# A transformer block on one core: another order of the work in the prologue and at the end, and the value products of the second eight heads in two groups

## The chip, the cores and the metric

The kernel runs on one core of one Trainium2 chip. The metric is the device time of one execution in microseconds, as the median of the runs of one kernel; lower is better. The engines are named as the profile names them: PE (TensorE), DVE (VectorE), ACT (ScalarE), POOL (GpSimd) and SP (SyncE, which here only issues DMAs).

## The reference

The input x has 16 batches of 256 tokens with 256 channels, in float32. One transformer block is computed on it:

```
h   = adaln(x, c, Wss1, bss1)                 # layernorm, scale and shift from silu(c) @ Wss + bss
q, k, v = split(h @ Wqkv + bqkv)              # 16 heads of 16 channels
s   = q k^T / 4 + attn_mask + attn_bias       # padded keys get the lowest float
o   = softmax(s) v
x   = x + o @ Wproj + bproj
h2  = adaln(x, c, Wss2, bss2)
out = x + gelu(h2 @ Wmlp1 + bmlp1) @ Wmlp2 + bmlp2      # exact gelu, Wmlp1 is 256 x 1024
```

## The kernel before

Everything is written by hand: each engine has its own program, and semaphores tie them together. Matrix products are done in three parts, with each operand split into a rounded part and a rest (`_hi`, `_lo`), in `products` (L968 to L976): hi by hi, lo by hi (or hi by lo), and so on, each a matmul of 128 by 256 or smaller.

The work has three stretches.

**The prologue** loads the weights, computes the modulation tables from the condition (`modulation`, L1096, `add_mod_bias`, L734), splits the weights of q, k and v (L521 to L523 on ACT, L358 to L363 on POOL, `split_wv`, L722, on DVE), and makes q and k of batch 0 tile by tile. The heads of q and k are laid out anew by way of DRAM: SP saves them into `qk_parts` (L301) and `load_rows` (L203) brings them back as `stack`, in two halves t=0 and t=1, six DMAs of 128 KB for each; three of each six are issued by SP, three by ACT. Then PE makes v of batch 0, transposes the normalized x of batch 1 (`transpose_x`, L978), makes the bias table (`bias_products`), q of batch 1 (`q_tiles`) and k of batch 1 (`k_tiles(1, job_x)`), in this order, and enters the first batch.

**The attention loop** (`batch`, L1151 on PE) goes over the 16 batches in eight steps s = 0 to 7, one for each pair of heads. Step s of batch b computes the scores of pair s (`scores`, L1013), and transposes the scores of the pair three steps back (`transpose_scores`, L1029). Between them: DVE adds the bias and takes the row maximum (`bias_and_max`, L786, instructions at L793), POOL subtracts it (`shift_unit`, L347, L350), ACT takes the exponential of what was transposed (`exp_unit`, L496, L500), into the probabilities. PE waits in `transpose_scores` for POOL's shift and for ACT's exponential of the pair before, as both PSUM banks of the transposes are then read; in `scores` it waits for DVE's maximum three banks back. Beside that the steps hold the work of neighbouring batches: s=0 the value products of heads 0 to 7 of batch b-1 (`attend(b-1, 0)`, L1044) and a transpose for b-2, s=1 v of b+1, s=2 the projection of b-2, s=3 `transpose_x(b+2)`, s=4 the value products of heads 8 to 15 of b-1 (`attend(b-1, 1)`, 32 matmuls in two groups of four heads), s=5 q of b+2, s=6 `transpose_o(b-1)`, s=7 k of b+2. In step 0 DVE also has `split_k(b+1)` and the statistics of x of batch b+3, for which it waits on that batch's load (`x_loaded`).

**The MLP** goes over the 16 batches again (`mlp_up`, `mlp_down`), its first parts inside the last two attention batches. In between stands an ending in which ACT does the first gelus (`gelu_part`), DVE splits them (`split_gelu`, L851), and PE goes on to `mlp_down(0)`.

Each engine runs its program in order, so what is written behind a wait waits too. That holds for the DMAs of SP, and for those that ACT issues.

Of the kernel before, what the change touches and what calls it, by code (L numbers as in the profile page):

```python
# [36 lines left out]
def build_block(nc, x, attn_bias, cond, attn_mask, key_padding, w_qkv, b_qkv, w_proj, b_proj,  # L37
# [23 lines left out]
    with ExitStack() as ctx:  # L61
# [62 lines left out]
        with nc.sbuf_tensor("more_probs", [P, 8, 2, S], F32) as more_probs:  # L124
# [42 lines left out]
        cond_transposed, siluT_ready, mod_products, mod_sum, mod_ready = (sem(n) for n in (  # L167
            "cond_transposed", "siluT_ready", "mod_products", "mod_sum", "mod_ready"))
# [4 lines left out]
        bias_ready, bq_scaled = sem("bias_ready"), sem("bq_scaled")  # L173
# [38 lines left out]

        def heads_apart(w, c, half):

            return w[:, c, 0:2 * H].rearrange("p (t d h m) -> p t h m d", h=2, m=4, d=D)[:, :, half]
# [7 lines left out]
        def _(sp):  # L223
# [18 lines left out]
            load_x(2)  # L242
            load_x(3)
# [6 lines left out]

            load_w2(0)
# [22 lines left out]
            def load_half(b, t, halves=(0, 1)):  # L274

                for half in halves:
                    load_rows(sp, b, t, half)
# [55 lines left out]
        def _(pool):  # L333
# [23 lines left out]

            rstd(0)  # L358
# [5 lines left out]
            pool.memset(pad_rows[:, 0], 1.0).then_inc(pad_rows_ready, 1)  # L364
            pool.wait_ge(ld_pad, 16)
            pool.tensor_scalar(pad_rows[:, 1], pad_keys[:], PAD_SCORE, None, ALU.mult).then_inc(pad_rows_ready, 1)
            rstd(1)
            for n in range(8):
# [56 lines left out]
        def _(act):  # L425
            act.dma_start(cnd, cond).then_inc(ld_cond, 16)
            for dst, src in ((qk_rows, b_qkv[0:2 * H]), (bias_rows[0:2], b_qkv[2 * H:3 * H]), (bias_rows[2:6], b_ss1),
# [6 lines left out]
            act.dma_start(pad_keys[:], key_padding).then_inc(ld_pad, 16)  # L434
# [857 lines left out]
```

## Time and profile before

| | |
|---|---|
| median of 3 runs | 565.64 us (564.46 to 568.21) |
| the profiled execution | 567.36 us, of which its span from first to last instruction is 565.6 us |
| prologue, to the first scores | 0 to 39.3 us |
| first batch | 39.3 to 64.3 us |
| a batch of the loop | 20.3 us |
| busy share of the span | PE 95%, PE weight load 84%, DVE 75%, POOL 60%, ACT 55% |

The profile is of one execution. Times count from the first instruction. A busy PE isn't PE at its peak: its matmuls are pipelined and at half the clock it is as busy as at full clock, so the granted clock (1.00 is 2.4 GHz, 0.50 is 1.2 GHz) is read beside it. DVE, POOL and ACT have idle time at every place of the loop; whether that matters is seen only from what waits for them at the step in question.

### The profile page before, as it was taken

To read this page: it belongs to the slowest core of one execution; us is meant where nothing else is said; L and a number is where in the kernel's file an instruction comes from. 1 tells how busy PE (TensorE), PEld (TensorE's weight loads), DVE (VectorE), ACT (ScalarE), POOL (GpSimd) and SP (SyncE) were. 2 spreads that over 40 slices of the span, in tenths; PEclk is the share of its full clock that TensorE was granted. 3 is DMA by queue.
4 is the path that set the end of the run, shared out by engine and by line. 5 is a ranking of instruction groups with operands and counts; after the bars stand their busy time and mean duration, and the time that the engine had idled before them with its cause. 6 is when DMAs were issued, how large, how long until landed. Compare 5 with 4: busy or idle time off the path is not lost.

```text
span 565.6 us, 19337 instructions
## 1 busy us (share of the span) xinstructions
PE 535.2 (95%) x6408; PEld 472.8 (84%) x6408; DVE 426.6 (75%) x1638; ACT 313.8 (55%) x661; POOL 340.3 (60%) x347
## 2 busy tenths in 40 slices
PE   3689999999999999999999999998999999999998
PEld 3688777877878878787787887778999999999998
DVE  3537588988998998998989888767666567665753
ACT  4223577776777776777778777663234322343240
POOL 3617699898898898889999888861111211112100
PEclk9866699999999999999999999999999999999999
DMA  8494558869767776877976766000000000000101
GB/s 309 153 158 95 112 105 178 145 113 175 151 103 159 154 114 143 176 119 156 189 159 98 149 132 111 6 2 20 19 19 19 19 31 25 19 19 19 37 20 38
DMA packets 38893, 56.05 MB, mean 99 GB/s; under 512 B 4743, under 2 KB 31693, under 8 KB 38861
## 3 DMA queue, kind: packets, MB, share of 16 engines
q1 hardware_dynamic: 37904, 54.05, 45.9%
q10 hardware_dynamic: 956, 1.61, 1.4%
q8 instruction: 16, 0.26, 0.2%
q14 instruction: 17, 0.13, 0.1%
HBM read 34.63 MB, written 20.99 MB: 98 GB/s over the span
## 4 chain that ended last, share of the span: by engine, by line
PE 89%; DVE 6%; issue 3%; DMA 1%; ACT 0%; DVEq 0%; POOL 0%; ACTq 0%; POOLq 0%
PE trans_ps L1040 11%; PE attn_ps L1056 10%; PE scores_ps L1024 10%; PE job_y L973 6%; PE attn_ps L973 5%; PE attn_ps L975 5%; PE attn_ps L974 5%; PE job_y L974 4%; PE job_y L975 4%; PE scores_ps L973 4%; PE scores_ps L975 4%; PE scores_ps L974 4%; PE job_y L982 3%; PE job_x L973 2%; DVE shifted L793 2%
## 5 line engine op out<-in xcount | busy, mean ns | idle before, releaser
L350 POOL TENSOR_TENSOR shifted<-shifted,row_max 128x512 f32<-128x512 f32 x256 | 260.9, 1046 | 43.3 <-DVE row_max L793 42.9
L793 DVE CUSTOM_DVE_ANT_0 shifted<-scores_ps,bias 128x256 f32<-128x256 f32 x512 | 186.3, 420 | 42.8 <-PE scores_ps L1024 38.9
L1040 PE MATMUL trans_ps<-ident,shifted 64*128 64x64 f32 x2048 | 88.9, 227 | 4.1 <-issue 2.2
L345 POOL TENSOR_TENSOR ln_rs<-ln_ve,minus_half 128x2 f32<-128x2 f32 x32 | 22.5, 702 | 115.7 <-DVE ln_ve L671 115.7
L1040 PEld LDWEIGHTS trans_ps<-ident,shifted 64*128 64x128 f32 x2048 | 80.5, 142 | 10.3 <-issue 9.9
L500 ACT ACTIVATE probs_t<-trans_ps 128x512 f32<-128x512 f32 x128 | 69.5, 597 | 30.0 <-PE trans_ps L1040 28.9
L500 ACT ACTIVATE more_probs<-trans_ps 128x512 f32<-128x512 f32 x128 | 69.7, 600 | 23.9 <-PE trans_ps L1040 23.8
L452 ACT ACTIVATE hT<-job_y,mod 128x256 f32<-128x256 f32 x32 | 16.3, 563 | 104.5 <-PE job_y L982 104.5
L1024 PE MATMUL scores_ps<-stack 49*128 49x256 f32 x512 | 65.9, 334 | 4.4 <-DVE row_max L793 3.7
L973 PE MATMUL attn_ps<-w_hi,gelu_hi 128*128 128x256 f32 x240 | 68.2, 284 | 1.1 <-DVE gelu_lo L861 1.1
L974 PE MATMUL attn_ps<-w_lo,gelu_hi 128*128 128x256 f32 x240 | 67.0, 279 | 0.0
L975 PE MATMUL attn_ps<-w_hi,gelu_lo 128*128 128x256 f32 x240 | 66.9, 279 | 0.0
L1024 PEld LDWEIGHTS scores_ps<-stack 49*128 49x128 f32 x512 | 40.4, 189 | 27.2 <-issue 19.4
L973 PE MATMUL scores_ps<-hT_hi,w_hi 128*128 128x256 f32 x176 | 49.6, 282 | 0.0
L975 PE MATMUL scores_ps<-hT_hi,w_lo 128*128 128x256 f32 x176 | 49.5, 281 | 0.0
L974 PE MATMUL scores_ps<-hT_lo,w_hi 128*128 128x256 f32 x176 | 49.5, 281 | 0.0
L973 PEld LDWEIGHTS attn_ps<-w_hi,gelu_hi 128*128 128x128 f32 x240 | 45.1, 188 | 1.3 <-issue 1.3
L974 PEld LDWEIGHTS attn_ps<-w_lo,gelu_hi 128*128 128x128 f32 x240 | 45.1, 188 | 0.0
L975 PEld LDWEIGHTS attn_ps<-w_hi,gelu_lo 128*128 128x128 f32 x240 | 45.1, 188 | 0.0
L861 DVE TENSOR_TENSOR gelu_lo<-shifted,gelu_hi 128x512 fp32r<-128x512 f32 x60 | 41.5, 692 | 2.0
L793 DVE DVE_READ_ACCUMULATOR2_ANT row_max<- 128x1 f32 x512 | 42.3, 83 | 0.0
L937 DVE TENSOR_TENSOR result<-attn_ps,tokens 128x512 f32<-128x512 f32 x15 | 10.4, 691 | 39.1 <-PE attn_ps L975 39.1
(179 smaller groups left out, 1294.6 us busy)
## 6 DMA issues: line engine op xcount, KB each, us to landing
stack<-qk_parts SPq DMA_DIRECT2D x186, 128.0 KB
qk_parts<-qk SPq DMA_DIRECT2D x30, 512.0 KB, 6.0
tokens<-in_x_dram SPq DMA_DIRECT2D x16, 256.0 KB, 5.1
out_dram<-result SPq DMA_DIRECT2D x15, 256.0 KB, 2.1
probs_t<-in_L_cond_Wmlp_dram SPq DMA_DIRECT2D x1, 1024.0 KB, 7.9
result<-in_L_cond_Wmlp_dram SPq DMA_DIRECT2D x4, 256.0 KB, 5.5
stack<-pad_scores SPq DMA_DIRECT2D x64, 4.0 KB
qk_parts<-qk SPq DMA_DIRECT2D x4, 256.0 KB, 2.7
```

Of the source, the lines that this page charges most:

```text
L345: pool.tensor_tensor(ln_rs[:], ln_ve[:], minus_half[:], ALU.pow).then_inc(ln_rstd, 1)
L350: pool.tensor_tensor(s, s, row_max[:, u, :].unsqueeze(2).to_broadcast([P, 2, S]), ALU.subtract).then_inc(shift_done, 1)
L500: act.activation(probs_of_pair[p].rearrange("p j t (q r) -> p (j t q) r", r=P)[:, :, 64 * half:64 * half + 64], trans_ps[half][:].rearrang ...
L793: dve.tensor_tensor_reduce(out=shifted[:, u % 8, qt], in0=scores_ps[SCORE_BANKS[u]][:, qt], in1=bias[:, qt], scale=1.0, scalar=-FLT_MAX, o ...
L861: dve.tensor_tensor(g_lo[:, part], gelu[:, part], g_hi[:, part].bitcast(F32), ALU.subtract).then_inc(gelu_split, 1)
L973: pe.matmul(out, l_hi, r_hi, start=(n == 0 and not begun), stop=False)
L974: pe.matmul(out, l_hi, r_lo, start=False, stop=False)
L975: last = pe.matmul(out, l_lo, r_hi, start=False, stop=(n == len(terms) - 1))
L982: last = pe.transpose(job_y[:, c, t * P:(t + 1) * P], xhat[:, t, c * P:(c + 1) * P], ident[:])
L1024: last = pe.matmul(scores_ps[SCORE_BANKS[2 * p + half]][:, qt], stack[rows, p // 4, 0, p % 4, qt * P:(qt + 1) * P], stack[rows, p // 4, 1, ...
L1040: last = pe.transpose(trans_ps[half][:, k, (2 * kt + qt) * 64:(2 * kt + qt + 1) * 64], shifted[rows, 2 * (p % 4) + k, qt, kt * P:(kt + 1) ...
L1056: last = pe.matmul(attn_ps[32 * k:32 * k + 32, g], v_ones[:, kt, h, :], probs_of_pair[h // 2][:, h % 2, kt], start=(kt == 0), stop=(kt == ...
```

## The change

- Prologue, tables: the copy of the q and k bias rows on DVE goes ahead of the scaling of the q weights; the transposes of the bias rows on PE go in between the two halves of `modulation(0)`; the bias columns are scaled straight out of PSUM, and the table is made with two instructions that read PSUM and don't wait for each other.
- Prologue, v weights: the rounding goes from DVE to ACT and the rest from DVE to POOL, behind `rstd(1)`.
- Prologue, POOL and ACT: the padding rows are made first on POOL, and their load is issued second on ACT.
- Prologue, saves and loads: the loads of x of batches 2 and 3 and of the first part of the w2 weights go behind other DMAs of SP, those of batch 3 and w2 behind the loads of batch 0's `stack`; ACT issues the saves of k, and the rounding of the projection's weights goes behind them.
- k of batch 1 is made by PE in step 2 of batch 0, no longer ahead of step 0; ACT and DVE split it in step 3, no longer in step 0. v of batch 1 then waits for q of batch 1 only.
- Loop: `attend(b-1, 1)` is cut in its two groups. Group 0 goes to the end of step 3, behind `transpose_x(b+2)`, group 1 stays in step 4.
- End: `split_h2(1)` of DVE goes ahead of the second unit of step 6 in the last batch; ACT rounds the gelus of chunk 0 (`round_gelu`), and DVE only takes the rest.

The diff, cut to its core:

```diff
@@ sync
-            load_x(2)
-            load_x(3)
...
-            load_w2(0)
...
             place_pads(0, 0)
             place_pads(0, 1)
-            for j in range(2):
-                for x0, split in ((Q_LO, q_split), (K_HI, k_split)):
-                    sp.wait_ge(split, j + 1)
-                    sp.dma_start(parts[0, x0:x0 + 2, j].rearrange("x d h n -> (d h) x n"),
-                                 qk[:, x0:x0 + 2, j].bitcast(F32)).then_inc(first_saved[j], 16)
+            load_x(2)
             for t in range(2):
-                sp.wait_ge(first_saved[t], 32)
-                load_half(0, t, halves=(0,))
+                save_first(sp, t, Q_LO, q_split)
+            load_first(sp, 0)
+            load_x(3)
+            load_w2(0)
             load_x(4)
             next_stack(1)
@@ gpsimd
+            pool.memset(pad_rows[:, 0], 1.0).then_inc(pad_rows_ready, 1)
+            pool.wait_ge(ld_pad, 16)
+            pool.tensor_scalar(pad_rows[:, 1], pad_keys[:], PAD_SCORE, None, ALU.mult).then_inc(pad_rows_ready, 1)
             rstd(0)
...
             rstd(1)
+            pool.wait_ge(wqkv_rounded, 5)
+            v = slice(2 * H, 3 * H)
+            pool.tensor_tensor(wqkv_lo[:, :, v], wqkv_raw[:, :, v], wqkv_hi[:, :, v].bitcast(F32),
+                               ALU.subtract).then_inc(wqkv_split, 1)
@@ scalar
+            act.activation(wqkv_hi[:, :, 2 * H:3 * H], wqkv_raw[:, :, 2 * H:3 * H], ACT.Copy).then_inc(wqkv_rounded, 1)
...
+            save_first(act, 0, K_HI, k_split)
+            evacuate_v(0, job_x, 0)
+            scale_high(1)
+            save_first(act, 1, K_HI, k_split)
             act.wait_ge(ld_proj, 16)
             round_weights(wproj_raw, wproj_hi[:])
-            evacuate_v(0, job_x, 0)
-            for t in range(2):
-                act.wait_ge(first_saved[t], 32)
-                load_rows(act, 0, t, 1)
-            scale_high(1)
+            load_first(act, 1)
...
+            def round_gelu(j):
+                act.wait_ge(gelu_ready, 2 * j + 2)
+                act.wait_ge(attended, 2 * B)
+                act.activation(gelu_hi[:, 2 * j:2 * j + 2], gelu[:, 2 * j:2 * j + 2], ACT.Copy).then_inc(gelu_rounded, 1)
...
             evacuate_attn(B - 1, 1)
+            round_gelu(0)
+            round_gelu(1)
             gelu_part(0, 2)
+            round_gelu(2)
             gelu_part(0, 3)
+            round_gelu(3)
             gelu_part(1, 0)
@@ vector
-                dve.tensor_tensor(mod[:, m], attn_ps[:, layer, 0:4 * B].rearrange("p (m b) -> p m b", b=B),
-                                  b_ss_col[:, m].unsqueeze(2).to_broadcast([P, 4, B]), ALU.add).then_inc(mod_sum, 1)
-                dve.wait_ge(mod_sum, layer + 1)
-                scales = mod[:, 4 * layer:4 * layer + CT]
-                dve.tensor_scalar(scales, scales, 1.0, None, ALU.add).then_inc(mod_ready, 1)
+                for m, plus in ((slice(4 * layer, 4 * layer + CT), 1.0), (slice(4 * layer + CT, 4 * layer + 2 * CT), 0.0)):
+                    ps = sums[:, m.start - 4 * layer:m.stop - 4 * layer]
+                    dve.scalar_tensor_tensor(mod[:, m], ps, plus, b_ss_col[:, m].unsqueeze(2).to_broadcast([P, CT, B]),
+                                             ALU.add, ALU.add).then_inc(mod_ready, 1)
...
+                    if s == 6 and chunk == 1:
+                        split_h2(1)
                     bias_and_max(b, 2 * s + 1)
-                    if s == 0 and nxt:
+                    if s == (0 if k_ps is job_y else 3) and nxt:
                         split_k(b + 1, k_ps)
@@ tensor
             pe.wait_ge(siluT_ready, 1)
-            modulation(0, ld_wss1)
-            transpose_x(0)
+            modulation(0, ld_wss1, m1=2)
             pe.wait_ge(ld_rows, 16 * 5)
             pe.wait_ge(qk_rows_ready, 1)
             pe.transpose(scores_ps[2][:, 0, 0:4], qk_rows_apart, ident[0:4, 0:4])
             pe.transpose(scores_ps[2][:, 0, 4:22], bias_rows, ident[0:18, 0:18]).then_inc(cols_transposed, 1)
+            modulation(0, ld_wss1, m0=2)
+            transpose_x(0)
...
             q_tiles(1)
-            pe.wait_ge(v_evacuated, 1)
-            k_tiles(1, job_x)
...
+                    if s == 2 and not prev:
+                        pe.wait_ge(v_evacuated, 1)
+                        k_tiles(1, job_x)
...
+                    if s == 3 and prev:
+                        attend(b - 1, 1, groups=(0,))
                     if s == 4 and prev:
-                        attend(b - 1, 1)
+                        attend(b - 1, 1, groups=(1,))
```

## Rows read from the trace of the kernel before

**Rows 1.** The page: PE's granted clock in 40 slices of the span, in tenths.
```profile
PEclk9866699999999999999999999999999999999999
```

**Rows 2.** Busy time by stretch: us, PE, PEld, DVE, ACT, POOL, clock, DMA share, GB/s.
```profile
25.39:39.04 13.65, 12.34 (x60) 12.25 (x59) 3.56 (x13) 2.80 (x6) 1.64 (x2) 0.50 1.03 180
39.04:42.45 3.41, 3.12 (x27) 2.61 (x26) 2.36 (x11) 1.81 (x4) 1.44 (x2) 1.00 0.70 209
49.28:66.34 17.06, 16.63 (x143) 14.98 (x144) 10.04 (x48) 8.07 (x17) 12.02 (x13) 0.50 0.51 86
39.33:64.28 24.95, 22.93 (x181) 20.49 (x180) 16.77 (x80) 10.17 (x21) 17.76 (x18) 0.63 0.41 96
185.88:206.22 20.34, 19.89 (x299) 16.19 (x298) 18.24 (x84) 14.70 (x32) 18.11 (x19) 1.00 0.78 143
```

**Rows 3.** Timeline of the prologue: start, duration, engine, line, operation [idle before <-releaser].
```profile
6.90 3.60 PE L1102 MATMUL attn_ps<-siluT,shifted 128*128 128x16 f32 x16 [3.27 <-DVE siluT L713]
...
12.78 0.91 DVE L742 TENSOR_SCALAR mod<-mod 128x32 f32<-128x32 f32 x1
...
16.19 0.55 PE L973 MATMUL scores_ps<-hT_hi,wqkv_hi 128*128 128x256 f32 x1 [4.43 <-DVE hT_lo L763]
...
21.95 0.46 ACT L535 ACTIVATE qk<-trans_ps,bias_cols 128x256 fp32r<-128x256 f32 x1
...
23.65 2.02 SPq L301 DMA_DIRECT2D qk_parts<-qk  x4
...
24.67 0.39 PE L973 MATMUL job_x<-wqkv_hi,hT_hi 128*128 128x256 f32 x1 [3.02 <-DVE wqkv_lo L726]
...
26.70 2.73 SPq L210 DMA_DIRECT2D stack<-qk_parts  x6
```

**Rows 4.** DMAs issued from 20 to 45 us: count, KB each, us to landing.
```profile
qk_parts<-qk SPq DMA_DIRECT2D x4, 256.0 KB, 2.7
...
tokens<-in_x_dram SPq DMA_DIRECT2D x1, 256.0 KB, 11.4
```

**Rows 5.** DMA view of the stretch from 28 to 39 us.
```profile
DMA packets 637, 1.58 MB, mean 144 GB/s; under 512 B 190, under 2 KB 275, under 8 KB 636
```

**Rows 6.** Timeline of PE in the first batch, steps 0 and 3.
```profile
39.33 0.50 PE L1024 MATMUL scores_ps<-stack 49*128 49x256 f32 x4
39.77 1.96 PE L1102 MATMUL attn_ps<-siluT,more_probs 128*128 128x16 f32 x16
...
47.14 0.50 PE L1024 MATMUL scores_ps<-stack 49*128 49x256 f32 x4 [1.07 <-DVE row_max L793]
```

**Rows 7.** Timeline of one loop batch, steps 3 to 5.
```profile
194.69 0.66 PE L1040 MATMUL trans_ps<-ident,shifted 64*128 64x64 f32 x16
...
195.47 1.09 ACT L500 ACTIVATE probs_t<-trans_ps 128x512 f32<-128x512 f32 x2 [1.52 <-PE trans_ps L1040]
...
195.95 0.50 PE L1024 MATMUL scores_ps<-stack 49*128 49x256 f32 x4
...
196.66 0.71 PE L1040 MATMUL trans_ps<-ident,shifted 64*128 64x64 f32 x16 [0.21 <-issue]
...
197.30 1.93 PE L1056 MATMUL attn_ps<-more_probs,v_ones 128*32 128x256 f32 x32
...
197.54 3.04 POOL L350 TENSOR_TENSOR shifted<-shifted,row_max 128x512 f32<-128x512 f32 x3
...
199.16 0.50 PE L1024 MATMUL scores_ps<-stack 49*128 49x256 f32 x4
...
199.51 0.66 PE L1040 MATMUL trans_ps<-ident,shifted 64*128 64x64 f32 x16
```

**Rows 8.** Line L685 (DVE): count, ns min/median/max.
```profile
L685 DVE SCALAR_TENSOR_TENSOR ln_nm<-ln_mv,ln_rs x18: 148/781/1041, 6.0 to 342.3; 128x2 f32<-128x2 f32 x18
```

**Rows 9.** Timeline at the end of the loop and ahead of the first down product.
```profile
368.80 0.36 PE L973 MATMUL job_y<-hT_hi,w_hi 128*128 128x256 f32 x1 [1.51 <-DVE hT_lo L693]
...
386.48 0.36 PE L973 MATMUL attn_ps<-w_hi,gelu_hi 128*128 128x256 f32 x1 [1.12 <-DVE gelu_lo L861]
```

More of the change, by code:

```diff
@@ L211, in load_rows, with save_first, load_first @@
                               src).then_inc(stack_loaded[t], 16)
+        def save_first(eng, t, x0, split):
+            eng.wait_ge(split, t + 1)
+            eng.dma_start(parts[0, x0:x0 + 2, t].rearrange("x d h n -> (d h) x n"),
+                          qk[:, x0:x0 + 2, t].bitcast(F32)).then_inc(first_saved[t], 16)
+        def load_first(eng, half):
+            for t in range(2):
+                eng.wait_ge(first_saved[t], 32)
+                load_rows(eng, 0, t, half)
         def heads_apart(w, c, half):
@@ L272, in save_side, with load_half @@
                              qk[:, x0:x0 + 2].rearrange("p x j n -> p (x j) n").bitcast(F32)).then_inc(parts_saved, 16)
-            def load_half(b, t, halves=(0, 1)):
-                for half in halves:
+            def load_half(b, t):
+                for half in range(2):
                     load_rows(sp, b, t, half)
@@ L840, in _ @@
                     shift_of(1)
-            split_wv()
             dve.wait_ge(ld_bias, 16 * 4)
             dve.tensor_tensor(bias[:], mask_raw[:], bias[:], ALU.add).then_inc(bias_ready, 1)
+            split_scaled(1)
             add_qkv_bias(0, 0, 4, qk_bias_products)
-            split_scaled(1)
             dve.wait_ge(x_loaded, 48)
@@ L858, in split_gelu @@
                 part = slice(2 * j, 2 * j + 2)
-                dve.tensor_copy(g_hi[:, part], gelu[:, part]).then_inc(gelu_rounded, 1)
+                if not (isinstance(c, int) and c == 0):
+                    dve.tensor_copy(g_hi[:, part], gelu[:, part]).then_inc(gelu_rounded, 1)
                 dve.wait_ge(gelu_rounded, 4 * c + j + 1)
@@ L873, in batch @@
                         split_q(b + 2)
+                    if s == 6 and chunk == 1:
+                        split_h2(1)
                     bias_and_max(b, 2 * s + 1)
-                    if s == 0 and nxt:
+                    if s == (0 if k_ps is job_y else 3) and nxt:
                         split_k(b + 1, k_ps)
@@ L904, in batch @@
                         first_residual(b - 2)
-                    if s == 6 and chunk == 1:
-                        split_h2(1)
                     if s == 7 and prev:
@@ L1003, in v_tiles @@
             def v_tiles(b, ps):
-                if ps is job_y:
+                if isinstance(b, int) and b == 1:
+                    pe.wait_ge(q_split, 4)
+                elif ps is job_y:
                     pe.wait_ge(k_split, 2 * b + 2)
@@ L1042, in transpose_scores, with attend @@
                 last.then_inc(transposed, 1)
-            def attend(b, j):
+            def attend(b, j, groups=(0, 1)):
                 pe.wait_ge(exp_done, UNITS * b + 8 * j + 8)
@@ L1051, in attend @@
                     pe.wait_ge(attn_evacuated, 2 * b + 1)
-                for g in range(2):
+                for g in groups:
                     for kt in range(2):
@@ L1058, in attend @@
                                              tile_position=(0, 32 * k))
-                last.then_inc(attended, 1)
+                if groups[-1] == 1:
+                    last.then_inc(attended, 1)
             def transpose_o(b):
@@ L1095, in _, with modulation @@
             last.then_inc(cond_transposed, 1)
-            def modulation(layer, loaded):
+            def modulation(layer, loaded, m0=0, m1=4):
                 pe.wait_ge(loaded, 16)
-                for m in range(4):
+                for m in range(m0, m1):
                     for c in range(CT):
@@ L1103, in modulation @@
                                          siluT[:, c], start=(c == 0), stop=(c == CT - 1))
-                last.then_inc(mod_products, 1)
+                if m1 == 4:
+                    last.then_inc(mod_products, 1)
             pe.wait_ge(siluT_ready, 1)
-            modulation(0, ld_wss1)
-            transpose_x(0)
+            modulation(0, ld_wss1, m1=2)
             pe.wait_ge(ld_rows, 16 * 5)
@@ L1208, in _ @@
             batch(0, prev=False, prev2=False)
-            pe.wait_ge(mod_sum, 2)
+            pe.wait_ge(mod_ready, 4)
             pe.wait_ge(qkv_bias_ready, 2)
```

35 lines of the change are left out of this document (13 added, 22 removed).

## The prediction

> **What bounds the kernel now.** I read the page's slices first. The reader is to see that PE's clock is full but for three slices near the start [rows 1]. The windows then give the stretches: from 25.39 to 39.04 us and from 49.28 to 66.34 us PE runs at half its clock, 1.2 GHz, and is busy nearly all of the time [rows 2]. So the prologue and the first batch are bound by PE at the low clock, and by what let the clock fall: ahead of 24.67 PE stood idle for 3.02 us, for the rest of the v weights from DVE, and in step 3 of batch 0 for 1.07 us [rows 3, 6]. A loop batch takes 20.34 us at full clock with PE busy for 19.89, DVE for 18.24 and POOL for 18.11 [rows 2]: PE bound, with three queues close behind it. In step 4 the timeline shows a stall: from scores to transposes it is 0.35 us in step 5 (199.16 to 199.51), but 0.71 in step 4 (195.95 to 196.66), since ACT's two exponentials, from 195.47 for 1.09, only then free the banks [rows 7]. That is 0.36 us a batch. The end shows two more waits, of 1.51 and 1.12 us [rows 9].
>
> **The prologue up to the first scores.** The second table instruction alone takes 0.91 us for 32 columns [rows 3]. Read from PSUM, and the two no longer one behind the other, I take 0.2 each, and the bias columns are out of the way: PE's first q product comes at about 14.7 rather than 16.19, a gain of 1.5. Between 0 (x's transposes, now last of PE's list, bind) and 2.0, I take 1.5. The v weights cost 0.6 on ACT and on POOL 1.0 to 1.7: a subtraction of this size takes 3.04/3 = 1.01 [rows 7], and the q and k parts in this stretch are no cheaper per column. Both are over by 18.5, and the q and k products of batch 0 end at 19 to 20 (they took 5.4 us from 16.19), so the wait of 3.02 goes. POOL's padding rows and the earlier load of the padding lie beside PE's modulation (3.60 us [rows 3]); rstd(0) has 3 us in hand before x is transposed; uncovered, they'd cost up to 1 us.
>
> PE's list then gives v at 19.2 to 20.7, transposes to 21.3, bias table, q(1): it is through at 26 to 28. Before, it came to the first scores at 39.33 without a wait [rows 6]. Now it waits for `stack`, half t=0, and this is the new bound. The second k rounding, at 21.95 for 0.46, comes at 20.4, and ACT issues the first k save behind it at 20.9 [rows 3]. A save lands 2.7 us after issue [rows 4]: 23.6. Before, the loads began at 26.70 [rows 3] and 1.58 MB, what the twelve loads and little else hold, went from 28 to 39 at 144 GB/s [rows 5]: 128 KB in 0.9 us, or 12.3/12 = 1.03 a load with the first latency. Six loads and the second k save (0.7 us) after 23.6 end at 30.5 to 31. Bounds: 28.5 if the six loads run at double that rate, 33 if both halves mix as they did before. I take 31.0: 8.3 us earlier than 39.33.
>
> **Batch 0.** It took 24.95 us at a mean clock of 0.63 [rows 2]. The change adds k(1), 12 matmuls: 2.6 us at the low clock, 1.4 at the high one; the idle 1.07 us of step 3 covers part of it [rows 6]. At 31.0 PE has idled for 3 to 5 us and is at the low clock, so the second modulation takes about 3.5 us where it took 1.96 [rows 3, 6]: with the scores +1.8. And a load is now late: x of batch 3 is issued behind SP's stack loads, at 27. The x load that stood there before took 11.4 us to land [rows 4], so this one comes at about 38, and DVE waits for it in step 0, ahead of units 2 and 3. PE's scores of step 2 need unit 2: I take 1.2 us, between 0 and 2.5. In return v(1), scores and k(1) now stand back to back from about 35 to 41.5, and just such a run of products ahead of 39.04 brought the clock back [rows 2]. In step 4 the small bias products and the wait for the exponentials come, and as after 42.45 and at 49.28 I expect the clock to fall again. Step 3 then begins at 41.9; steps 3 to 7 took 64.28 - 47.14 = 17.1, nearly all at the low clock; with the fall somewhere between 42.5 and 46 they take 15.3 to 17.4. Batch 1 begins between 57.2 and 59.3, I take 58.2: **6.1 us earlier** than 64.28.
>
> The Trainium skill, "TensorE: Matmul & The Clock Gate", section "HAM oscillation — how this bites in real kernels", says that a wait between two bursts of products puts the array back to half rate, so that the next burst starts slow. The trace agrees: the clock is at 0.50 from 25.39, behind the 3.02 us of idle time. It speaks against this change, which puts a longer pause ahead of batch 0; with a full clock there, the sum would be 1.8 us lower.
>
> **The loop.** Half of `attend` is 1.86/2 = 0.93 us [rows 7]. In step 3 it stands where PE would wait: transposes of pair 0 at 194.69, the next at 197.3 instead of 196.66, past the exponentials' end at 196.56. The group needs only exponentials that the transposes ahead of it waited for already. Step 5 begins 0.36 earlier, less 0.05 for one more break in the list: 0.3. But the scores of step 4 start 0.93 later, and DVE with them: units 8 and 9 end at about 199.0 rather than 198.1. Behind them stand `split_scaled` and the little instruction of L685, which takes 148 ns at best, 781 as a rule and 1041 at most for two columns [rows 8]: it sits out POOL's instruction of 1.01 us. DVE's unit 12 is then ready at 202.8 to 203.3, and the scores of step 7 need it at 203.05. So a batch gains 0.1 to 0.35; a loss of 0.1 is possible if L685 always takes its longest. I take 0.2, for 15 batches **3.0 us** (-1.5 to 5.2).
>
> For that term the Trainium skill, "SBUF — State Buffer", section "Who interferes with whom", has a rule: a DVE instruction with two SBUF inputs, when POOL was first and reads SBUF, is blocked for the whole of POOL's instruction. By it L685 always waits for POOL's end and the loop gains 1.5 us; with its shortest time it would gain 5. The spread of L685's times agrees.
>
> **The end.** `split_h2(1)` starts one unit (0.69 us) earlier, and PE's wait of 1.51 [rows 9] shrinks by that: **0.7 us** (0 to 1.5). DVE has four casts less, but ACT puts four copies of 0.6 us ahead of the gelu that the next x transposes wait for, and these stand ahead of `mlp_down(0)` on PE: the wait of 1.12 [rows 9] changes its name. 0, between -0.8 and +0.8.
>
> **The sum.** 6.1 + 3.0 + 0.7 = 9.8 us. From the profiled execution's 567.36 that gives 557.6, from its span 555.8. It stands 1.7 above the median of the runs; from the median, 565.64 - 9.8 = 555.8, rounded 556.
>
> **The rivals.**
> 1. *The clock holds.* If the work from 41.5 on is dense enough, steps 3 to 7 take about 11.2 us, the loop's length without the previous batch's work. Then stack of batch 1 binds: k(1) is split at 45.4, saved by 48.6, and six loads take 7.3: 55.9. Gain 8.4, and 0.9 for the low clock that lasted until 66.34 [rows 2]; in all 13.0: 552.6. For it: the idle 1.07 is filled. Against: step 4's small products.
> 2. *The loop gives it back.* DVE is 0.9 late in step 5 and the wait moves into steps 6 and 7. Gain 6.1 + 0 + 0.7: 558.8. For it: DVE's 18.24 of 20.34 and L685.
> 3. *The loads eat the prologue.* Stack t=0 at 33, x of batch 3 at 40, batch 1 at 62: gain 2.3 + 3.0 + 0.7 = 6.0, or less loop: 559.6 to 562.
> 4. *Slower: the low clock outlasts batch 0.* Before, it rose again at 66.34, in the first value products. If it stays low through batch 1, PE's 19.9 us of that batch become at least 34, or +14 against a gain of 9.8: about 570. It decides if the clock is at 0.50 for over 10 us of batch 1 or later. Against: no loop batch before shows any fall.
>
> **How the numbers follow.** Forecast 0.52, rival 1 0.22, rival 2 0.13, rival 3 0.09, rival 4 0.04. The predicted time is the forecast's, 556.0; its own range is 553 to 560. The range reaches to the lower bound of rival 1 with the loop's 5.2 (550) and to rival 3: 549.5 to 562. About 1% (5.7 us) is what a measurement of this kernel can tell from no change. Faster by over 1% (under 560.0): nearly all of the forecast, rival 1, most of rival 2 and a little of rival 3: 0.80. Within 1%: 0.16. Slower: 0.04.
>
> **What would show it.** First q product near 14.7; no wait ahead of v; an idle stretch of 3 to 5 us ahead of the first scores, ended by a DMA, and scores at 31; a DVE wait for a token load in batch 0; the clock at 0.50 there and again from step 4; batch 1 at 57 to 59.5; no gap between scores and transposes in step 4, but one ahead of the scores in step 7; a batch of 20.1 us; PE's wait for the split h2 down to 0.8. The prediction is wrong if the first scores come past 33, if the clock's low stretches end before 45 or last into batch 1, or if a loop batch takes 20.3 or more.

## The result and the profile after

The changed kernel takes **560.34 us** (median of 14 runs, 558.24 to 562.87) beside 566.32 us for the kernel before on the same chip (14 runs, 563.78 to 568.37): ratio **0.9898** [0.9875, 0.9921], faster by 1.0%. By medians that is 6.0 us, where 9.8 had been forecast; the two profiled executions, with spans of 565.6 and 556.4 us, stand 9.2 us apart. The prediction's 556.0 is 4.3 us too low. The result lies in its range of 549.5 to 562, but 0.3 us outside the forecast's own 553 to 560.

The page's slices and the windows of the changed kernel, columns as in [rows 1] and [rows 2]:

```profile
PEclk9968999999999999999999999999999999999999
```

```profile
25.20:31.92 6.72, 0.07 (x1) 0.03 (x1) 1.14 (x5) 2.45 (x5) 0.69 (x1) 0.80 1.03 154
29.17:39.41 10.24, 7.49 (x35) 7.03 (x36) 4.50 (x23) 1.09 (x2) 3.17 (x4) 0.50 0.86 154
39.41:46.24 6.83, 6.63 (x78) 5.74 (x79) 5.81 (x30) 4.34 (x9) 6.01 (x7) 1.00 0.26 90
46.24:49.65 3.41, 3.41 (x30) 3.29 (x29) 2.62 (x13) 1.09 (x2) 3.41 (x4) 0.50 0.52 150
31.92:55.93 24.01, 21.72 (x193) 19.56 (x194) 15.92 (x80) 10.14 (x21) 17.21 (x18) 0.77 0.61 133
176.88:197.26 20.38, 19.94 (x296) 16.14 (x297) 18.11 (x84) 14.74 (x31) 18.07 (x19) 1.00 0.77 142
318.94:340.49 21.55, 19.77 (x296) 15.97 (x296) 18.96 (x84) 14.63 (x30) 18.39 (x19) 1.00 0.67 124
```

PE's clock is at 0.50 for 13.65 us in all, where it was there for 30.71 in the two stretches of [rows 2], and for 3.42 more from 42.45. That holds from about 19 us on: ahead of 18.93 us (21.97 in the kernel before) the trace has no record of the clock, and the views count 1.00 there. The products say otherwise. The 24 of q and k take 5.11 us from 14.05, 0.21 each, as those of v of batch 1 do at 0.50; the 12 behind them take 1.41, 0.12 each. The kernel before is alike: its first modulation takes 3.60 us and its second, at full clock, 1.96 [rows 3, 6]. So the start of both kernels runs at the lower rate too, and "full but for three slices" in the prediction is not so. Ahead of batch 0 stands a stretch of 6.72 us with one matmul in it. Batch 0 runs at a mean clock of 0.77 rather than 0.63. A loop batch is as long as before.

The timeline of the prologue and of batch 0, the rows that answer to [rows 3] and [rows 6]:

```profile
10.79 0.29 DVE L753 SCALAR_TENSOR_TENSOR mod<-attn_ps,bias_cols 128x32 f32<-128x32 f32 x2 [1.64 <-PE attn_ps L1117]
14.05 0.55 PE L985 MATMUL scores_ps<-hT_hi,wqkv_hi 128*128 128x256 f32 x1 [2.44 <-DVE hT_lo L775]
...
19.16 0.28 PE L985 MATMUL job_x<-wqkv_hi,hT_hi 128*128 128x256 f32 x1
...
20.57 0.60 PE L994 MATMUL job_y<-ident,xhat 128*128 128x128 f32 x4
...
22.79 4.43 SPq L210 DMA_DIRECT2D stack<-qk_parts  x6
...
31.92 0.80 PE L1038 MATMUL scores_ps<-stack 49*128 49x256 f32 x4 [6.65 <-DMA stack<-qk_parts]
32.65 3.59 PE L1117 MATMUL attn_ps<-siluT,more_probs 128*128 128x16 f32 x16
...
36.77 0.76 DVE L684 BATCH_NORM_STATS2 ln_st<-tokens 128x6 f32<-128x256 f32 x2 [2.29 <-DMA tokens<-in_x_dram]
...
39.63 0.50 PE L1038 MATMUL scores_ps<-stack 49*128 49x256 f32 x4
...
55.93 0.50 PE L1038 MATMUL scores_ps<-stack 49*128 49x256 f32 x4 [1.37 <-DMA stack<-qk_parts]
```

The wait of 3.02 us ahead of v is gone (19.16 has none); in its place PE waits 6.65 us for `stack`. The first scores come 7.4 us earlier, batch 1 8.35 us earlier (64.28 to 55.93), and there PE waits for the next `stack`.

Steps 4 to 7 of a loop batch, scores of step 4 to scores of step 7; the rows that answer to [rows 7]:

```profile
187.87 0.51 PE L1038 MATMUL scores_ps<-stack 49*128 49x256 f32 x4
188.21 0.66 PE L1054 MATMUL trans_ps<-ident,shifted 64*128 64x64 f32 x16
188.55 3.04 POOL L356 TENSOR_TENSOR shifted<-shifted,row_max 128x512 f32<-128x512 f32 x3
188.61 0.42 DVE L805 CUSTOM_DVE_ANT_0 shifted<-scores_ps,bias 128x256 f32<-128x256 f32 x1 [1.11 <-PE scores_ps L1038]
...
189.80 0.51 PE L1038 MATMUL scores_ps<-stack 49*128 49x256 f32 x4
...
189.99 0.87 DVE L721 SCALAR_TENSOR_TENSOR hT_lo<-job_y,mod,hT_hi 128x256 fp32r<-128x256 f32 x2
...
190.78 0.83 DVE L706 SCALAR_TENSOR_TENSOR ln_nm<-ln_mv,ln_rs 128x2 f32<-128x2 f32 x1
...
190.92 0.19 PEld L985 LDWEIGHTS job_y<-hT_hi,wqkv_hi 128*128 128x128 f32 x1 [0.24 <-DVE hT_lo L721]
190.92 0.39 PE L985 MATMUL job_y<-hT_hi,wqkv_hi 128*128 128x256 f32 x1
...
192.53 0.51 PE L1038 MATMUL scores_ps<-stack 49*128 49x256 f32 x4
...
192.90 0.68 DVE L834 TENSOR_TENSOR tokens<-job_x,tokens 128x512 f32 x1
...
193.69 0.25 PE L1085 MATMUL attn_ps<-ident,attn_t 64*128 64x64 f32 x1 [0.15 <-issue]
...
194.41 0.50 PE L1038 MATMUL scores_ps<-stack 49*128 49x256 f32 x4
```

The stall of step 4 is gone (187.87 to 188.21: 0.34 us, as forecast). A unit is one head's bias and row maximum on DVE, two in each step, so units 8 and 9 are those of step 4. They now start late, since the scores of step 4 come behind the moved group. Behind them stands DVE's split of h (L721), and step 5's q products wait for it. Behind that stands L706, and DVE comes late to the residual of batch b-2 (L834), which ends at 193.58. PE's `transpose_o` (L1085) waits in the program for that residual (`x1_ready`), and starts at 193.69: this is the wait of step 6. From the starts of the scores, the mean steps of batches 3 to 12, in us:

| kernel | s=3 | s=4 | s=5 | s=6 | batch |
|---|---|---|---|---|---|
| before | 1.60 | 3.19 | 2.54 | 1.66 | 20.33 |
| changed | 2.52 | 1.93 | 2.73 | 1.82 | 20.34 |

Steps 3 and 4 together give 0.34 us a batch, steps 5 and 6 take 0.35 back. Steps 0 to 2 and 7 are equal within 0.01.

Batch 14 and the end (PE unless the row says DVE), which answer to [rows 9]:

```profile
332.94 1.41 DVE L714 TENSOR_TENSOR hT_lo<-hT,hT_hi 128x512 fp32r<-128x512 f32 x1
...
334.40 0.39 PE L985 MATMUL job_y<-hT_hi,w_hi 128*128 128x256 f32 x1 [1.56 <-DVE hT_lo L714]
...
340.49 0.51 PE L1038 MATMUL scores_ps<-stack 49*128 49x256 f32 x4
...
359.34 0.36 PE L985 MATMUL job_y<-hT_hi,w_hi 128*128 128x256 f32 x1 [0.44 <-DVE hT_lo L714]
362.04 1.93 PE L1070 MATMUL attn_ps<-probs_t,v_ones 128*32 128x256 f32 x32 [0.40 <-DVE attn L818]
...
375.35 0.66 PE L1094 MATMUL job_x<-ident,attn 128*128 128x128 f32 x4 [0.56 <-DVE attn L818]
...
376.85 0.66 PE L994 MATMUL job_y<-ident,xhat 128*128 128x128 f32 x4 [0.84 <-ACT shifted L574]
```

Where the 9.2 us between the two spans lie:

| stretch | before | changed | gain |
|---|---|---|---|
| start to batch 1 | 64.28 | 55.93 | 8.35 |
| batches 1 and 2 | 40.18 | 39.29 | 0.89 |
| batches 3 to 13 | 223.48 | 223.72 | -0.24 |
| batch 14 | 20.68 | 21.55 | -0.87 |
| batch 15 to the end | 216.98 | 215.91 | 1.07 |

The medians lie 3.2 us less apart than the spans. The profiled execution of the kernel before took 567.36 us, 1.0 above its median, and that of the changed kernel 558.24, 2.1 below its own. The profiled execution of the changed kernel was its shortest run (mean clock 0.988); six of its 14 runs had 0.982 and took 560.8 to 562.9 us. A mean of 0.982 over 560 us is 2 x 0.018 x 560 = 20 us at half clock, where 0.988 is 13. The kernel before varies in the same way: in the 56 runs that stand beside the experiments, from 558.48 us at 0.991 to 568.91 at 0.964. At the same mean clock of 0.982 four of them took 561.1 to 563.8, where the changed kernel's six took 560.8 to 562.9, so at equal clock the two kernels hardly differ. That suggests that what the change as a whole bought is above all less time at half clock. It is a comparison of few runs, no experiment holds the clock equal, and the mean clock alone does not give the time: in experiment 4 a run at 0.990 took 562.28 us, with 4.14 us of waiting at full clock in it.

### The profile page after: what moved, and what is told of

Read it like the earlier page. It is cut to its first block, busy times and chain, and to the rows that moved or that the text cites. A ratio compares the mean times of both kernels' runs of the same rounds, so it can differ in the third digit from the quotient of the medians.

```text
span 556.4 us, 19360 instructions
## 1 busy us (share of the span) xinstructions
PE 525.8 (95%) x6408; PEld 462.9 (83%) x6408; DVE 415.6 (75%) x1632; ACT 317.1 (57%) x666; POOL 340.2 (61%) x348
## 4 chain that ended last, share of the span: by engine, by line
PE 74%; DVE 11%; issue 7%; DMA 4%; ACT 2%; DVEq 1%; SPq 1%; POOL 0%; ACTq 0%
PE attn_ps L1070 8%; PE scores_ps L1038 8%; PE trans_ps L1054 7%; DVE shifted L805 6%; PE attn_ps L985 5%; PE attn_ps L986 5%; PE attn_ps L987 5%; PE scores_ps L985 4%; PE scores_ps L986 4%; PE scores_ps L987 4%; PE job_y L985 4%; PE job_y L994 3%; PE job_y L986 3%; PE job_y L987 2%; DMA stack<-qk_parts 2%
## 5 line engine op out<-in xcount | busy, mean ns | idle before, releaser
L1054 PE MATMUL trans_ps<-ident,shifted 64*128 64x64 f32 x2048 | 86.6, 224 | 1.0 <-issue 0.2
L1054 PEld LDWEIGHTS trans_ps<-ident,shifted 64*128 64x128 f32 x2048 | 79.0, 139 | 3.4 <-issue 2.8
```

The lines of the kernel that those rows point to most:

```text
L1054: last = pe.transpose(trans_ps[half][:, k, (2 * kt + qt) * 64:(2 * kt + qt + 1) * 64], shifted[rows, 2 * (p % 4) + k, qt, kt * P:(kt + 1) ...
```

## The experiments

Three questions: what does the cut of `attend` bring by itself, and what takes it back (theory A: DVE's split of h; A': L706 behind POOL); what bounds the stretch to batch 1 (clock, loads, or the late k of batch 1); what do the edits of the end bring.

**1. The cut alone, and everything but the cut.** The edit is added to the kernel before, and taken out of the changed one:

```diff
+                    if s == 3 and prev:
+                        attend(b - 1, 1, groups=(0,))
                     if s == 4 and prev:
-                        attend(b - 1, 1)
+                        attend(b - 1, 1, groups=(1,))
```

> The kernel before with one part of the change alone: the value products of heads 8 to 15 in two groups, group 0 behind the token transposes in step 3. Theory A (the wait only moves: DVE's split of h is late for q in step 5 and its row maximum is late for the scores of step 7): in the profile steps 3 and 4 together take 4.45 us instead of 4.79, step 5 2.73 instead of 2.54, step 6 1.8 instead of 1.66, a batch of the loop 20.3 us as before, and the batch that holds the first MLP part 0.9 longer; the time is that of the kernel before or up to 1.5 us more. Rival B (the split does bring 0.3 us a batch, and something in the rest of the change takes it back): batch 20.0 us, 561.5 us where the kernel before has 566.

> The changed kernel with the value products of heads 8 to 15 put back whole into step 4. Theory A: batch 20.32 us, step 4 3.19 again, steps 5 and 6 at 2.54 and 1.66, the time 0 to 1.5 us below the changed kernel, that is 559 to 560.5, a ratio to the kernel before of 0.988 +- 0.003. Rival B: 4 us more than the changed kernel, ratio 0.997.

The cut alone: 568.72 us beside 565.4, ratio 1.0114 [1.0059, 1.0169]; a loop batch 20.34, batches 1 to 13 263.66 us as before, batch 14 1.09 us longer:

```profile
339.88 0.39 PE L973 MATMUL job_y<-hT_hi,w_hi 128*128 128x256 f32 x1 [1.75 <-DVE hT_lo L693]
...
365.88 0.45 PE L973 MATMUL job_y<-hT_hi,w_hi 128*128 128x256 f32 x1 [1.51 <-DVE hT_lo L693]
```

That first wait is the whole cost that the trace shows in the loop. The remaining 2 us of the median are more than I can place. The mean clocks of its runs, 0.964 to 0.976, lie lower than those of the kernel before beside it (0.966 to 0.991). In its profiled run the clock is at half from 365.99 to 369.41, right behind the wait of 1.51 us in the last batch, and from batch 15 to the end it takes 218.15 us where the kernel before takes 216.98. Other traces have the same wait without that fall; experiment 4 comes back to it.

Without the cut: 558.35 us, 0.9908 [0.9875, 0.9941], a batch of 20.33, batch 14 20.67. The prologue and the end alone are as fast as the whole change, or faster: the ratios overlap, but the medians are 2.0 us apart (558.35 and 560.34), and at the same mean clock its runs are the shorter ones too (at 0.982 558.4 and 560.1 us beside 560.8 to 562.9). The cut brought nothing; by these runs it cost 1 to 2 us, of which the traces show 0.88 in batch 14.

**2. What takes it back.** First the split of h between units 8 and 9 of DVE:

```diff
                     bias_and_max(b, 2 * s)
+                    if s == 4 and nxt2:
+                        split_scaled(b + 2)
...
                     bias_and_max(b, 2 * s + 1)
...
-                    if s == 4 and nxt2:
-                        split_scaled(b + 2)
```

then L706 as well, moved ahead of the scores of step 4; and that move alone:

```diff
-                    if u == 6 and nxt3:
+                    if u == 5 and nxt3:
                         rstd(b + 3)
...
-                    if s == 4 and nxt3:
+                    if s == 3 and nxt3:
                         shift_of(b + 3)
```

> The changed kernel, where DVE splits h of batch b+2 (L721) between units 8 and 9 in step 4 and no longer behind unit 9. Theory A: q in step 5 no longer waits, step 5 back at 2.54; DVE has no less work, so scores of step 7 still wait for the row maximum, and step 6 grows from 1.82 to about 1.95. A batch 20.2 us, the time 1 to 2.5 us below the changed kernel. Rival C (q of step 5 waits for something else, as ACT's rounding of h): step 5 stays at 2.73.

> As the kernel with h split between units 8 and 9, and besides the small instruction of L706 goes from step 4 to the end of step 3, where DVE now idles for 1.1 us, with POOL's rstd one unit earlier. Theory A: both waits behind step 4 go: steps 3 and 4 4.45, step 5 2.54, step 6 1.66, a batch 20.0 us, and the time 4 to 5 us below the changed kernel: 556. Rival D (PE's step 7 or POOL, with 18.1 us of work in 20.3, becomes the bound): a batch stays at 20.2 to 20.3.

> The changed kernel, where only the small instruction of L706 moves from step 4 to the end of step 3 on DVE, with POOL's rstd one unit earlier; h is split behind unit 9 as in the changed kernel. Theory A': the two waits have two causes, the order of the h split (step 5) and the 0.8 us that L706 spends behind POOL's instruction (step 6). Then step 5 stays at 2.73, step 6 goes to 1.66, a batch takes 20.15 to 20.2 us, and the time is 2 us below the changed kernel. Rival: one cause, the order of the h split; then both steps stay as in the changed kernel and a batch takes 20.3.

| kernel | median, ratio | s=5 | s=6 | batch |
|---|---|---|---|---|
| changed | 560.34, 0.9898 [0.9875, 0.9921] | 2.73 | 1.82 | 20.34 |
| split of h first | 556.15, 0.9891 [0.9839, 0.9943] | 2.56 | 1.66 | 20.00 |
| and L706 moved | 556.04, 0.9886 [0.9838, 0.9935] | 2.57 | 1.66 | 20.00 |
| only L706 moved | 557.92, 0.9852 [0.9814, 0.9891] | 2.73 | 1.66 | 20.18 |

Step 5 hangs on the split of h alone, as theory A has it. Step 6 hangs on L706, as A' has it: with L706 out of the way DVE's residual comes earlier. That the first of these kernels gets step 6 back too I had not expected; its timeline shows how:

```profile
208.58 0.87 DVE L721 SCALAR_TENSOR_TENSOR hT_lo<-job_y,mod,hT_hi 128x256 fp32r<-128x256 f32 x2
209.08 0.50 PE L1038 MATMUL scores_ps<-stack 49*128 49x256 f32 x4
...
210.05 0.16 DVE L706 SCALAR_TENSOR_TENSOR ln_nm<-ln_mv,ln_rs 128x2 f32<-128x2 f32 x1
...
210.22 4.05 POOL L356 TENSOR_TENSOR shifted<-shifted,row_max 128x512 f32<-128x512 f32 x4 [0.34 <-DVE row_max L805]
```

POOL now waits for unit 9, and L706 falls into its idle 0.34 us: 0.16 us, where it took 0.83 beside POOL's instruction in the changed kernel. The Trainium skill, "SBUF — State Buffer", section "Who interferes with whom", has a DVE instruction with two SBUF inputs blocked by a POOL instruction that came first and reads SBUF. The two rows agree: in the changed kernel L706 ends at 191.61, where POOL's third subtraction ends (188.55 + 3.04), and without POOL's work it takes 0.16. The ratios of the three kernels overlap with that of the changed kernel; for the first two the kernel before had faster runs in their set. The batch of 20.00 in the trace is what tells them apart: 0.34 us by the 11 batches from 3 to 13 is 3.7 us, and the medians differ by 560.34 - 556.15 = 4.2.

**3. Batch 14.** There DVE also makes the split of h2 for the first MLP chunk (`round_h(0)`, `split_modulated(0)`) behind unit 9. It goes between units 8 and 9 too, on top of the split of h first:

```diff
+                    if s == 4 and chunk == 0:
+                        dve.wait_ge(v_products, B)
+                        round_h(0)
+                        split_modulated(0)
```

> The kernel with h split between units 8 and 9, and besides the split of the first h2 (chunk 0, batch 14) is put between units 8 and 9 too. Theory A: step 5 of batch 14, 4.18 us now where the kernel before has 2.98, falls to about 3.5, and the time by 0.7 us to 555.4. Rival: POOL's instructions hold the cast and the subtraction up all the same, and the step stays above 4.

554.34 us, 0.9787 [0.9749, 0.9826]. Step 5 of batch 14 takes 3.18 us where the changed kernel takes 4.19, and the wait in it 0.56 instead of 1.56:

```profile
331.74 0.38 PE L985 MATMUL job_y<-hT_hi,w_hi 128*128 128x256 f32 x1 [0.56 <-DVE hT_lo L714]
```

By medians the step from the kernel with h split first is 1.8 us (556.15 to 554.34). So some 4.7 us in all by the traces (3.7 and 1.0) stood behind two groups of DVE instructions on the wrong side of one unit.

**4. The way to batch 1.** k of batch 1 ahead of batch 0, as in the kernel before, with its split on ACT and DVE in step 0 again; 48 unused products of 128 by 256 in PE's long wait; x of batch 3 loaded ahead of the `stack` of batch 0:

```diff
             q_tiles(1)
+            pe.wait_ge(v_evacuated, 1)
+            k_tiles(1, job_x)
```

```diff
             q_tiles(1)
+            pe.wait_ge(k_split, 2)
+            for _ in range(48):
+                pe.matmul(trans_ps[0][:, 0], wqkv_hi[:, 0, 0:P], hT_hi[:, 0], start=True, stop=True)
```

```diff
+            load_x(3)
             load_first(sp, 0)
-            load_x(3)
```

> The changed kernel with k of batch 1 made ahead of step 0 of batch 0 again, in the 6.65 us in which PE now waits for the stack loads. Theory P (its place in step 2 costs its full 1.5 to 2.6 us and makes the stack loads of batch 1 late): first scores still at 31.9, step 2 of batch 0 1.3 us shorter, no DMA wait ahead of batch 1, and 2 to 3 us less in the time: 557.5. Rival Q (in step 2 it is hidden or it brings the clock back): step 2 waits for the row maximum instead, the low clock lasts longer, and the time stays within 1 us of the changed kernel or grows.

> The changed kernel with 48 products (128 x 256, into a free bank, their results unused) put into the 6.65 us in which PE waits for the stack loads ahead of batch 0. Theory H (PE's clock falls in that wait, and batch 0 pays): granted clock 1.00 at the first scores, the second modulation 2.0 us instead of 3.6, v of batch 1 1.5 instead of 2.6, batch 0 3 us shorter unless another wait takes its place; time 557.5 or less. Rival I (batch 0 is then bound by the loads: x of batch 3 at 36.8, stack of batch 1 at 55.9): the clock is full but batch 1 begins at 55 all the same, and the time is that of the changed kernel.

> The changed kernel with SP's load of x of batch 3 ahead of the loads of the stack of batch 0. Theory: DVE's wait for that load (2.29 us at 36.77 in the changed kernel) is gone, but PE does not feel it, since PE's own work in steps 0 and 1 ended later: the scores of step 2 come no earlier. In return the first scores wait up to 1 us longer, as 256 KB more stand ahead of the stack: first scores 32 to 33, batch 1 at 55.9 to 56.5, median 560 to 561. Rival, the term of 1.2 us in the prediction: PE did wait by way of DVE's unit 2, and batch 1 begins 1.2 us earlier, at 54.7, median 559.

*k early*: 558.46 us, 0.9872 [0.9828, 0.9915]. PE waits 3.92 instead of 6.65 us ahead of batch 0, and not at all ahead of batch 1, which begins at 52.35. That run's clock was low in one stretch only, 29.90 to 40.14, so the 3.6 us earlier are not all the edit's; by medians it is 1.9 us, within the intervals. That the wait for the stack of batch 1 hangs on k of batch 1 is shown.

*Filled wait* (48 products whose results nothing reads): 560.65 us, 0.9899 [0.9856, 0.9942], no gain. The windows, and PE behind three waits (the second one ends with the first scores of batch 1):

```profile
25.00:32.20 7.20, 7.04 (x60) 6.86 (x59) 2.44 (x10) 2.45 (x5) 1.11 (x2) 1.00 1.05 148
32.20:54.75 22.55, 17.10 (x192) 15.00 (x192) 16.32 (x80) 10.13 (x21) 17.95 (x18) 1.00 0.66 136
54.75:61.58 6.83, 4.98 (x52) 2.87 (x52) 2.91 (x12) 1.08 (x2) 2.04 (x2) 0.50 1.04 128
```

```profile
38.90 0.50 PE L1038 MATMUL scores_ps<-stack 49*128 49x256 f32 x4 [2.27 <-DVE row_max L805]
...
56.60 0.80 PE L1038 MATMUL scores_ps<-stack 49*128 49x256 f32 x4 [4.14 <-DMA stack<-qk_parts]
...
337.28 0.39 PE L985 MATMUL job_y<-hT_hi,w_hi 128*128 128x256 f32 x1 [1.55 <-DVE hT_lo L714]
```

The clock is full through batch 0, and PE's time saved turns into a wait of 4.14 us, behind which the clock falls after all. In this kernel the loads, not the clock, set when batch 1 begins. The low stretch of 6.83 us then falls into batch 1: batches 1 and 2 take 41.63 us, where they take 39.29 in the changed kernel.

In batch 14 the profiled run loses 1.27 us more (22.82 beside 21.55) with the changed kernel's code. There too the clock falls, within 0.8 us behind the wait of 1.55 us for L714:

```profile
334.60:338.06 3.46, 1.91 (x30) 1.65 (x27) 3.42 (x12) 2.35 (x5) 2.08 (x2) 1.00 1.08 134
338.06:341.47 3.41, 3.41 (x38) 3.19 (x38) 2.19 (x10) 0.85 (x2) 2.16 (x3) 0.50 0.10 12
```

The second kernel of experiment 2 does the same at 331.91 us (22.71 in batch 14), and the cut alone at 365.99. The changed kernel has the same wait and no fall. So a wait of 1.5 us in full work costs PE at times 1.2 us more than itself; what decides it no run here shows.

*x of batch 3 early*: 560.37 us, 0.9895 [0.9856, 0.9934]. DVE's wait of 2.29 us is gone, the first scores come at 32.03, batch 1 at 56.28. The theory holds: in the changed kernel PE does not wait for that load. With the wait filled it does: DVE waits 2.85 us for x of batch 3 there, and PE 2.27 us at 38.90 for the row maximum behind it.

Of the prologue's edits only these two, k of batch 1 and x of batch 3, were undone. How the 8.35 us to batch 1 divide among the tables, the v weights, the padding and the saves no run shows.

**5. The end undone.** DVE rounds the gelus again, and `split_h2(1)` is back behind the second unit:

```diff
                     if s == 6 and nxt2:
                         split_q(b + 2)
-                    if s == 6 and chunk == 1:
-                        split_h2(1)
...
-            round_gelu(0)
-            round_gelu(1)
...
-                if not (isinstance(c, int) and c == 0):
+                if True:
```

> The changed kernel with its edits of the end undone: DVE rounds the gelus again, and the second half of the split of h2 in the last batch stands behind the second unit of step 6. Theory: the wait for that split, 0.44 us in the changed kernel, is back at about 1.5 and the rest of the end is as before, so from the start of batch 15 to the last instruction it takes 0.7 to 1.1 us longer than the 215.9 of the changed kernel, 216.6 to 217.0; median 561.0 to 561.5. Rival: ACT's four copies cost PE what DVE's four casts cost, and the wait moved is hidden by the next one: 215.9 again, no difference.

562.63 us (12 runs), 0.9948 [0.9918, 0.9978]. From batch 15 to the end it takes 560.2 - 343.48 = 216.72 us, 0.81 more than the changed kernel, as expected:

```profile
363.40 0.36 PE L981 MATMUL job_y<-hT_hi,w_hi 128*128 128x256 f32 x1 [1.51 <-DVE hT_lo L710]
378.86 0.66 PE L1090 MATMUL job_x<-ident,attn 128*128 128x128 f32 x4 [0.49 <-DVE attn L814]
381.07 0.35 PE L981 MATMUL attn_ps<-w_hi,gelu_hi 128*128 128x256 f32 x1 [1.12 <-DVE gelu_lo L869]
```

The wait of 1.51 is back, and the new one of 0.40 ahead of `attend` is gone; behind them 1.61 us of waits (0.49 and 1.12) stand for 1.40 (0.56 and 0.84). By medians the difference is 2.3 us: half of its runs had a mean clock of 0.978 or 0.979, which none of the changed kernel's runs had; its six at 0.985 took 560.2 to 562.2, the changed kernel's two 559.8 and 561.4. Its prologue is the same code, so how the clock falls there is not fixed by the prologue's code; what tips it stays open.

**6. All together, and the wait filled again.** The edits of 3 and the early k; then 30 unused products in addition:

> The version of the run with both splits of h pulled ahead of unit 9 (554.3 us, batch 1 from 56.99, a loop batch of 20.00 us), and in addition k of batch 1 made ahead of batch 0, as in the kernel before. Theory P: batch 1 waits for its stack, whose saves hang on k of batch 1; with k early that wait is gone here as well, and batch 1 begins at 52 to 53.5, the loop batch stays at 20.00 and step 5 of batch 14 at 3.2: the two gains add up, span 549 to 550.5, median 550 to 552.5, ratio about 0.974. Rival: what batch 0 gains is given back behind it, since the first batches then wait for DVE or for loads of their own; batch 4 would begin as late as in the run without k early, and the median would be 554 again.

> The version with both splits of h pulled forward and k of batch 1 made early (552.99 us; in its profiled run the clock was at 0.50 from 30.33 to 54.23 us and batch 0 took 26.12 us), and in addition 30 unused products of 128 by 256 in the wait of 3.86 us ahead of the first scores. It adds work whose result nothing reads. Theory C, the clock costs it: with the products the clock stays full from the prologue through batch 0, as it did with 48 of them in the changed kernel; the wait of 4.14 us for the stack of batch 1 that stood behind batch 0 there does not come back, since k of batch 1 is early; batch 0 takes 20 to 22 us, batch 1 begins at 51.5 to 53.5, the span is 548 to 550 and the runs lie closer together: median 549.5 to 551.5, ratio 0.971 to 0.974. Rival L, the loads set the pace of batches 0 and 1: PE is only done sooner and waits for the stack of batch 1 by 2 us or more; batch 1 begins at 55 or later, median 553 or more, and the clock makes no difference here either.

Together: **552.99 us** (549.66 to 557.02, 6 runs), 0.9752 [0.9709, 0.9795], the best version; its run at 0.985 took 553.46, where three of the kernel before at 0.985 took 560.4 to 562.0. The loop batch of 20.00 and step 5 of batch 14 of 3.19 us came as expected; batch 1 did not come at 52 to 53.5 in the profiled run, but at 57.37, with no wait for its stack:

```profile
20.09:30.33 10.24, 7.30 (x63) 7.09 (x62) 5.02 (x14) 3.63 (x9) 5.80 (x8) 1.00 0.94 209
30.33:54.23 23.90, 21.67 (x150) 19.63 (x150) 13.53 (x69) 7.65 (x16) 13.02 (x14) 0.50 0.58 129
31.25:57.37 26.12, 24.36 (x180) 21.91 (x180) 15.85 (x80) 9.41 (x21) 16.16 (x17) 0.56 0.50 114
```

Here the clock stays at half for 23.90 us although PE is busy for 21.67 of them. The fastest of its six runs had a mean clock of 0.991 and took 549.66, the slowest 0.972 and 557.02. Beside experiment 3 the intervals overlap: that the early k adds to it is not shown.

With 30 unused products: 554.4 us, 0.9804 [0.9771, 0.9838]. Both theories missed. Batch 1 begins at 55.02 with no wait for its stack (rival L is out), but the clock fell within batch 0 all the same (theory C is out): 23.70 us at a mean of 0.71:

```profile
31.30:55.00 23.70, 20.85 (x180) 18.92 (x180) 16.67 (x80) 9.61 (x21) 15.89 (x16) 0.71 0.57 127
```

So here the filled wait didn't carry the clock through batch 0. In experiment 4 it did, with 48 products and k of batch 1 in step 2; which of the two makes the difference stays open.

## Why the prediction was right or wrong

**Right in direction and range**, for about half of its reasons. By its own signs it is wrong in one: a loop batch of 20.3 us or more was named as one of them, and it takes 20.34.

- *The first q product*: 14.7 forecast, 14.05 measured. The table's two instructions take 0.29 us for both, where 0.2 each was taken. The wait ahead of v is gone, as forecast.
- *First scores*: 31.0 forecast, 31.92 measured, with the wait for `stack` t=0 as the new bound. The loads were issued at 22.79, earlier than the 23.6 taken; to the first scores they took 9.1 us, not 7.4. PE was through at 25.2, earlier than the 26 to 28 given, so the idle stretch is 6.65 us rather than 3 to 5; the low clock behind it and the second modulation (3.5 forecast, 3.59) came as said. The rule of the Trainium skill that was weighed there, "TensorE: Matmul & The Clock Gate", section "HAM oscillation — how this bites in real kernels", that a wait between two bursts of products puts the array back to half rate, holds in that place: 0.07 us of matmuls from 25.20 on, and the clock at 0.50 from 29.17. The 1.8 us taken for the low clock there were 1.93 in step 0 (4.25 us, beside 2.32 with the wait filled). Where the prediction has the sum 1.8 us lower with a full clock, it can only mean the time: the sum of the gains would be higher. Experiment 4 shows that batch 1 would not have begun earlier for it.
- *x of batch 3*: DVE waited, 2.29 us. The price of 1.2 us was wrong: at the low clock PE's own modulation, scores and v reached to 39.6, and DVE's unit 2 was ready before that. Experiment 4 shows it at 0 here, and at 2.27 us where the clock is full.
- *Batch 0*: the clock came back during v (39.41 measured), as forecast. It fell again at 46.24, at the start of step 5 and just behind the 42.5 to 46 given, but only for 3.41 us and not until batch 1. In the 6.83 us ahead of that fall PE was busy for 6.63. Step 3 began at 41.67 (41.9 forecast), but steps 3 to 7 took 14.26 us, where 15.3 to 17.4 had been taken. Batch 1 was forecast for 58.2 and came at 55.93: a mis-sized term, 6.1 for 8.35. The value is that of rival 1, 55.9, with the wait it named: PE held the clock longer and then waited for the stack of batch 1.
- *The loop*, the step that failed: +3.0 us forecast, -0.22 measured over batches 1 to 14 (284.34 us before, 284.56 after), and -1.11 over batches 3 to 14, as the 0.89 us of batches 1 and 2 also hold the end of the low clock, which lasted until 66.34 before. The prediction counted what the scores of step 4, 0.93 us later, do to DVE's units and to L706, and looked for the wait in step 7. It did not ask who else waits for DVE in between: the q products of step 5 wait for the split of h behind units 8 and 9 (0.19 us), and L706 behind that takes another 0.16 in step 6, where PE's `transpose_o` waits for DVE's residual. That is rival 2, which had been given 0.13; only the gap that it and the forecast had ahead of the scores of step 7 did not come. In batch 14 the same place in the list holds a longer instruction (L714, 1.41 us), and there 0.87 us are lost that no step of the prediction had.
- *The end*: +0.7 forecast, 1.07 by the rows, 0.81 by the experiment. The 1.51 us wait shrank to 0.44, more than the one unit counted; a new one of 0.40 came behind. The copies on ACT, taken at 0, gave 0.20: waits of 1.60 before and 1.40 after.
- *The sum*: the two large misses have opposite signs, 8.35 for 6.1 and about 0 for 3.0, so 9.2 us between the spans stand beside 9.8. That agreement is luck. What no step had is that the runs spread by the clock: the changed kernel's profiled run was its best, and the medians are 6.0 us apart.

## What to carry to other kernels

When a group of matmuls moves earlier, list every instruction that each engine behind it issues until its next idle time, and for each one who waits for it, and not only the unit that the next scores wait for. The repair is often one line: an instruction that PE waits for goes ahead of one that nobody waits for yet (here 0.34 us a batch, and 1.0 us in batch 14). And where PE's clock falls, read the mean clock of every run beside its time before a difference of 1% is put down to an edit: the runs of one and the same kernel lie 10 us apart here, the longer ones at the lower clock.

## What the runs showed of the hardware that was not expected

- In one execution the clock stayed at 1.2 GHz for 23.90 us in which PE was busy for 21.67; the same 180 matmul records of batch 0 kept PE busy for 24.36 us there, at a mean clock of 0.56, and for 20.85 us, at 0.71, in the kernel with the wait filled.
- In three profiled executions the clock fell for 3.41 us in otherwise full work, each time within 1 us behind a wait of 1.5 us of PE in batch 14 or 15, at 331.91, 338.06 and 365.99 us; in others the same waits passed without a fall.
- Ahead of its first record of the clock, at 18.93 and 21.97 us, the trace gives 1.00, while the products stand 0.21 us apart, as at 0.50.
- With the prologue's code unchanged, the clock's low stretches differ between kernels and between runs of one: the changed kernel and the one with only its end undone, 0.982 to 0.988 and 0.978 to 0.985.
- DVE's instruction for two columns took 0.16 us in POOL's idle time and 0.83 beside it; the split of 128 by 512 (L714) took 1.41 us in batch 14 and 0.69 at the median of its 16 times.
